# Local attention: the centring products in four 64x64 tiles of the array, a shorter root, and new orders of the work

## The diff under test

The centring products are no longer 128x128 with a block-diagonal matrix: each becomes four products of 64x64, one for each image (rows of the array) and each half of the patches (columns of the array), written to a bank of its own for each image. The 16 products of a unit are issued in two blocks of eight instead of four of four, and ScalarE squares a block image by image. The reciprocal root takes eleven steps instead of twelve (two Newton steps become one step of third order, its constant factor 0.375 moved into the weights), with at most one operand in PSUM in most of them. The orders on ScalarE, TensorE, VectorE and GpSimd are new; on VectorE the steps of the root are spread singly between the other instructions of the second unit of a pair, `weights` and `shift` are split into their parts, and the reciprocal of the denominators comes later. The diff, cut to the core (the new order on VectorE is left out):

```diff
-ROOT_STEPS = 3 * NEWTON + 1
+ROOT_FACTOR = 0.375
...
-        halves(1, self.k.w_q, lambda i: self.bank[1][64 * i:64 * i + 64, 0:64], C ** -0.5)
-        halves(2, self.k.w_proj, lambda i: self.bank[0][64 * i:64 * i + 64, 0:64])
+        halves(1, self.k.w_q, lambda i: self.bank[1][64 * i:64 * i + 64, 0:64], C ** -0.5 * ROOT_FACTOR)
+        halves(2, self.k.w_proj, lambda i: self.bank[0][64 * i:64 * i + 64, 0:64], ROOT_FACTOR)
...
-    ROOTING = ROOT_STEPS + 1
+    ROOTING = 10
...
-        root = t.sb("root", [P, 68])
+        root, product = t.sb("root", [P, 68]), t.sb("product", [P, 68])
...
-        x_bank = [t.ps(f"x_bank{i}", [P, 4, 2, 64]) for i in range(2)]
+        x_bank = [t.ps(f"x_bank{i}", [P, 8, 64]) for i in range(2)]
...
+        def patch_tile(slot, half, n, img, side):
+
+            i, j = n // 4, n % 4
+            return pixel[slot][64 * img:64 * img + 64, i, j // 2, half, 64 * side:64 * side + 64, j % 2]
 
...
+                        if pair_in(r + lag):
+                            features(r + lag, at(slot, lag), 1 - half)
                         if unit_in(u - 2):
                             sum_pixels(u - 2, half)
                             normalise(u - 2, half)
-                        if pair_in(r + lag):
-                            features(r + lag, at(slot, lag), 1 - half)
...
-                def square_pixels(r, slot, half, i):
-
-                    act.wait_ge(x_turned, 8 * r + 4 * half + i + 1)
-                    bank = x_bank[i % 2]
-                    if i == 0 and half == 0:
+                def square_pixels(r, slot, half, img, part):
+
+                    act.wait_ge(x_turned[img], 4 * r + 2 * half + part + 1)
+                    if part == 0 and half == 0:
                         wait(act, rooting, ROOTING * (r - 2) + 1)
-                    for j in range(4):
-                        for img in range(2):
-                            group = 16 * half + 4 * i + j
-                            last = act.activation(bank[:, j, img], bank[:, j, img], ACT.Square,
-                                                  accum_out=squares[slot % 2][:, group, img:img + 1])
-                    last.then_inc(summed_squares, 1)
+                    for n in range(8):
+                        group = 16 * half + 8 * part + n
+                        last = act.activation(x_bank[img][:, n], x_bank[img][:, n], ACT.Square,
+                                              accum_out=squares[slot % 2][:, group, img:img + 1])
+                    last.then_inc(summed_squares[img], 1)
...
                 def body(r, slot):
                     for half in range(2):
                         u, lag, nxt = 2 * r + half, 1 + half, at(slot, 1)
+                        ahead, other = at(slot, lag), 1 - half
+                        if pair_in(r - 1):
+                            normalise_text(r - 1, half)
+                        if half and pair_in(r + 1):
+                            patch_means(r + 1, nxt)
                         if pair_in(r + 2):
                             reorder(r + 2, at(slot, 2), half, 0)
                         if unit_in(u - 1):
                             exponential(u - 1)
-                        if half and pair_in(r + 1):
-                            patch_means(r + 1, nxt)
                         if pair_in(r + 2):
                             reorder(r + 2, at(slot, 2), half, 1)
                         if pair_in(r + lag):
-                            square_pixels(r + lag, at(slot, lag), 1 - half, 0)
+                            square_pixels(r + lag, ahead, other, 1, 0)
+                        if pair_in(r + lag):
+                            square_pixels(r + lag, ahead, other, 0, 0)
                         if pair_in(r + 2):
                             reorder(r + 2, at(slot, 2), half, 2)
-                        if pair_in(r + lag):
-                            square_pixels(r + lag, at(slot, lag), 1 - half, 1)
+                        if pair_in(r + 2):
+                            reorder(r + 2, at(slot, 2), half, 3)
                         if unit_in(u - 2):
                             turned(u - 2)
-                        if pair_in(r + 2):
-                            reorder(r + 2, at(slot, 2), half, 3)
                         if pair_in(r + lag):
-                            square_pixels(r + lag, at(slot, lag), 1 - half, 2)
+                            square_pixels(r + lag, ahead, other, 1, 1)
                         if half and pair_in(r + 1):
                             affine_means(r + 1)
-                        if pair_in(r + lag):
-                            square_pixels(r + lag, at(slot, lag), 1 - half, 3)
                         if half and pair_in(r + 1):
                             move_queries(r + 1, nxt)
-                        if pair_in(r - 1):
-                            normalise_text(r - 1, half)
+                        if pair_in(r + lag):
+                            square_pixels(r + lag, ahead, other, 0, 1)
                 over_pairs(body)
...
-                def turn_pixels(r, slot, half, i):
-
-                    pe.wait_ge(reordered, 8 * r + 4 * half + i + 1)
-                    wait(pe, summed_squares, 8 * r + 4 * half + i - 1)
-                    for j in range(4):
-                        last = pe.matmul(x_bank[i % 2][:, j].rearrange("p m c -> p (m c)"),
-                                         patches(slot, half, i, j), k.centre[:], start=True, stop=True)
-                    last.then_inc(x_turned, 1)
+                last = [None, None]
+
+                def tile_pair(banks, slot, half, n, weights):
+
+                    for img in range(2):
+                        block = slice(64 * img, 64 * img + 64)
+                        for side in range(2):
+                            last[img] = pe.matmul(banks[img][64 * side:64 * side + 64, n % 8], patch_tile(slot, half, n, img, side),
+                                                  weights[block, block], start=True, stop=True)
+
+                def turn_pixels(r, slot, half, part):
+
+                    pe.wait_ge(reordered, 8 * r + 4 * half + 2 * part + 2)
+                    for img in range(2):
+                        wait(pe, summed_squares[img], 4 * r + 2 * half + part)
+                    for n in range(8 * part, 8 * part + 8):
+                        tile_pair(x_bank, slot, half, n, k.centre)
+                    for img in range(2):
+                        last[img].then_inc(x_turned[img], 1)
...
                 def body(r, slot, halves=(0, 1)):
                     for half in halves:
                         u, lag, nxt = 2 * r + half, 1 + half, at(slot, 1)
-                        prev = slot if half else at(slot, -1)
-                        if pair_in(r + lag):
-                            turn_pixels(r + lag, at(slot, lag), 1 - half, 0)
+                        prev, other = slot if half else at(slot, -1), 1 - half
                         if unit_in(u):
                             keys(u, slot, half, 0)
+                        if unit_in(u):
                             keys(u, slot, half, 1)
                         if unit_in(u - 1):
-                            values(u - 1, prev, 1 - half, 0)
+                            values(u - 1, prev, other, 0)
                         if pair_in(r + lag):
-                            turn_pixels(r + lag, at(slot, lag), 1 - half, 1)
+                            turn_pixels(r + lag, at(slot, lag), other, 0)
                         if unit_in(u):
                             keys(u, slot, half, 2)
                         if unit_in(u - 1):
-                            values(u - 1, prev, 1 - half, 1)
+                            values(u - 1, prev, other, 1)
                         if unit_in(u):
                             keys(u, slot, half, 3)
                         if unit_in(u - 1):
-                            values(u - 1, prev, 1 - half, 2)
+                            values(u - 1, prev, other, 2)
                         if unit_in(u - 2):
                             turn(u - 2)
                         if pair_in(r + lag):
-                            turn_pixels(r + lag, at(slot, lag), 1 - half, 2)
+                            turn_pixels(r + lag, at(slot, lag), other, 1)
                         if unit_in(u - 2):
                             project(u - 2, at(slot, -1), half)
-                        if unit_in(u - 1):
-                            values(u - 1, prev, 1 - half, 3)
                         if half and pair_in(r + 1):
                             prepare_b(r + 1)
-                        if pair_in(r + lag):
-                            turn_pixels(r + lag, at(slot, lag), 1 - half, 3)
+                        if unit_in(u - 1):
+                            values(u - 1, prev, other, 3)
                         if half and pair_in(r + 1):
                             queries(r + 1)
                         if half == 0 and pair_in(r + 1):
...
```

(157 more changed lines are left out.)

## The computation

```python
def _L0_tok_ref(features, ln_q_w, ln_q_b, Wq, ln_kv_w, ln_kv_b, Wkv, proj_w, proj_b, conv_stride, num_heads):
    ...
    x = features.reshape(b, c, h, s, w, s)                       # s = 4
    reduce_feats = x.mean((3, 5)).reshape(b, c, hw).transpose(0, 2, 1)
    unf = x.transpose(0, 1, 2, 4, 3, 5).reshape(b, c, hw, n).transpose(0, 2, 3, 1)   # n = 16 pixels of a patch
    q = _ln(reduce_feats, ln_q_w, ln_q_b) @ Wq.T
    q = q.reshape(b, hw, num_heads, d).transpose(0, 2, 1, 3)     # 8 heads of 8
    kv = _ln(unf, ln_kv_w, ln_kv_b) @ Wkv.T
    kv = kv.reshape(b, hw, n, 2, num_heads, d).transpose(3, 0, 4, 1, 2, 5)
    k, v = (kv[0], kv[1])
    attn = jax.nn.softmax(jnp.einsum('bhpd,bhpnd->bhpn', q * scale, k), axis=-1)
    aggre = jnp.einsum('bhpn,bhpnd->bhpd', attn, v)
    aggre = aggre.transpose(0, 2, 1, 3).reshape(b, hw, c)
    return reduce_feats + aggre @ proj_w.T + proj_b
```

## Where the time went without the edit

| | |
|---|---|
| time, median of 3 runs | 1499.47 us (1499.3 to 1503.75) |
| profiled execution | 1498.42 us, its span 1496.4 us |
| TensorE matmul / weight load busy | 1411.2 us (94%) / 1308.6 us (87%) |
| VectorE / ScalarE / GpSimd busy | 1157.2 us (77%) / 1087.9 us (73%) / 804.5 us (54%) |
| centring products, L502 (matmul) | 2048 records, 292.2 us busy |
| squares of the centred pixels, L421 | 2048, 431.5 us busy |
| mean granted TensorE clock | 0.974 of full speed |

### Profiler output for the unedited kernel

The page is one execution under the profiler, slowest core; times in us unless marked ns, Lnnn a source line. Parts: engine busy times, 40 slices in busy tenths (PEclk is TensorE's granted clock), DMA queues, the critical chain, the costliest instruction groups (busy, mean ns, idle before and its releaser), DMA issues. The chain is left out here.

```text
span 1496.4 us, 42013 instructions
## 1 busy us (share of the span) xinstructions
PE 1411.2 (94%) x14511; PEld 1308.6 (87%) x14511; DVE 1157.2 (77%) x2532; ACT 1087.9 (73%) x5823; POOL 804.5 (54%) x767
## 2 busy tenths in 40 slices
PE   5899999999999999999999768889899999969998
PEld 4899999999999999999999658889799999955665
DVE  3889999999999999999999848564567777773554
ACT  6888888888888888888887154554567677754554
POOL 4387878787888888787878415220810100112221
PEclk7999999999999999999999979999999999988999
DMA  7322222222222222222220040040200000002444
GB/s 224 139 86 86 86 86 86 86 85 81 77 81 79 85 84 86 86 86 85 86 96 1 1 113 2 3 171 4 57 30 2 30 30 30 30 30 64 94 90 90
DMA packets 83909, 106.57 MB, mean 71 GB/s; under 512 B 70467, under 2 KB 73539, under 8 KB 74563
## 3 DMA queue, kind: packets, MB, share of 16 engines
q1 hardware_dynamic: 83426, 101.99, 21.9%
q10 hardware_dynamic: 288, 2.10, 0.4%
HBM read 87.30 MB, written 18.87 MB: 71 GB/s over the span
## 5 line engine op out<-in xcount | busy, mean ns | idle before, releaser
L421 ACT ACTIVATE x_bank<-x_bank 128x64 f32<-128x64 f32 x2048 | 431.5, 279 | 37.8 <-PE x_bank L502 37.7
L421 ACT ACTIVATION_READ_ACCUMULATOR x_bank<-x_bank 128x1 f32 x2048 | 404.5, 230 | 0.0
L359 POOL TENSOR_TENSOR wv<-wv 128x1024 f32<-128x1024 f32 (+2 forms) x192 | 279.7, 1457 | 147.8 <-DVE wv L671 137.8
L502 PE MATMUL x_bank<-centre,pixel 128*128 128x128 f32 x2048 | 292.2, 288 | 15.7 <-ACT x_bank L421 8.2
L537 PE MATMUL v_bank<-w_v,pixel 128*128 128x128 f32 x2048 | 294.8, 287 | 7.3 <-DVE wv L671 7.2
L502 PEld LDWEIGHTS x_bank<-centre,pixel 128*128 128x128 f32 x2048 | 269.7, 202 | 17.3 <-issue 16.5
L530 PE MATMUL k_bank<-w_k,pixel 128*128 128x128 f32 x2048 | 273.3, 282 | 3.8 <-DVE kq L634 3.8
L537 PEld LDWEIGHTS v_bank<-w_v,pixel 128*128 128x128 f32 x2048 | 263.0, 198 | 13.4 <-DVE wv L671 8.9
L530 PEld LDWEIGHTS k_bank<-w_k,pixel 128*128 128x128 f32 x2048 | 256.8, 197 | 4.4 <-DVE kq L634 4.4
L671 DVE TENSOR_TENSOR wv<-v_bank,weight 128x512 f32<-128x512 f32 x256 | 174.4, 681 | 53.7 <-PE v_bank L537 50.8
L409 ACT ACTIVATE pixel<-x_half 128x256 f32<-128x256 f32 x512 | 208.3, 487 | 6.5 <-DMA x_half<-in_x 6.4
(11 more groups left out here) (192 smaller groups left out, 2443.9 us busy)
## 6 DMA issues: line engine op xcount, KB each, us to landing
x_half<-in_x SPq DMA_DIRECT2D x62, 1024.0 KB, 5.0
tokens_buffer<-h_scratch SPq DMA_DIRECT2D x1, 6144.0 KB, 18.2
h_scratch<-tokens_buffer SPq DMA_DIRECT2D x6, 1024.0 KB, 4.2
res<-h_scratch SPq DMA_DIRECT2D x32, 192.0 KB, 2.7
out<-final SPq DMA_DIRECT2D x32, 192.0 KB, 2.3
h_scratch<-tokens_buffer SPq DMA_DIRECT2D x2, 2048.0 KB, 16.3
x_half<-in_x ACTq DMA_DIRECT2D x2, 1024.0 KB, 6.3
h_scratch<-in_txt SPq DMA_DIRECT2D x1, 2048.0 KB, 10.3
```

The costliest lines, as they stand in the source:

```text
L359: pool.tensor_tensor(s[:, 0:m], s[:, 0:m], s[:, m:2 * m], ALU.add).then_inc(agg_part, 1)
L421: last = act.activation(bank[:, j, img], bank[:, j, img], ACT.Square, accum_out=squares[slot % 2][:, group, img:img + 1])
L502: last = pe.matmul(x_bank[i % 2][:, j].rearrange("p m c -> p (m c)"), patches(slot, half, i, j), k.centre[:], start=True, stop=True)
```

## Forecast, written ahead of the run

TensorE was taken as the limit. Of 0.95 us freed a unit, VectorE's wait allows 0.78; the root adds 0.12, ScalarE's hold-ups take some: 0.6 us a unit, 39 us, giving 1460 us, range 1434 to 1507.

## On the chip

Change in run time: -2.7%.

The changed kernel takes 1461.73 us (1458.42 to 1462.99) against 1500.36 us before: a ratio of 0.973, 95% interval 0.971 to 0.9751, or 39 us faster. The profiled execution has a span of 1456.4 us.

What follows compares the result with a forecast made beforehand.

Steps and rivals of the forecast that it cites:

- The centring products: In each unit's centring on TensorE: 64x64 tiles at 0.020 us a record, about 2.8 us for 3.76, freeing 0.95 us.
- main step: VectorE's wait for value products, 44.5 us in 57 units, is what a faster TensorE can give; afterwards VectorE sets the pace.
- The slower way: Centring on TensorE: row tiles bring no overlap, 4.2 us for 3.76, 29 us in all, 1529 us; slower had chance 0.25.
- The term that was mis-sized: Reciprocal root on VectorE: eleven steps for twelve, one a pair at some 0.23 us, adds 0.12 us a unit.
- The cap of 0.78 us a unit: In the unit loop: of the 0.95 us of TensorE freed a unit, only VectorE's wait of 0.78 us can come through.
- ScalarE's blocks: ScalarE squares whole blocks from banks without a second buffer and will hold TensorE up at times; no separate size given.

## Afterwards

### Why the prediction was right, and where its reasons were not

The time was right: 1460 us was forecast and 1461.73 us measured, 0.6 us a unit forecast and 0.63 measured (39.5 us over 63 units). The account behind it was wrong in its main step, and that the sum came out so close is luck.

**Main cause.** Two engines held the loop before, each by itself: TensorE over the whole pair (busy 400.00 of 400 us), and VectorE in the one unit of each pair that computes the reciprocal root (14.04 us for that unit, of which 0.31 us waiting, against 11.31 us for the other). The change relieves both, and only both together pay in full. With the tiles kept and VectorE's old program put back the kernel took 1502.60 us, no gain; with the tiles taken out and the rest kept (the new orders of the other engines included) 1489.46 us, 11 us gained; with both 1461.73 us, 39 us gained.

**The centring products.** Forecast: 0.020 us a record and, with two ways into the tiles, 2.8 us a unit for 3.76. Measured: 0.0175 us a record and some 2.6 us, the ways out included (0.11 us each), which the forecast had put at nothing. The estimate was on the right side and cautious. The Trainium skill, page "TensorE: Matmul & The Clock Gate", part 3 on packing small matmuls, states that tiles in different rows and columns of the array work at the same time; the trace agrees, since four tiles bring a record every 0.0175 us where two column tiles bring one every 0.032 us.

**The slower way.** The prediction's fear was that tiles in different rows would not overlap, that a record would take the 0.032 us of two column tiles, and that the time would be 1529 us. The 0.0175 us a record rule it out.

**Where the step failed.** The prediction took VectorE's wait before its value products, 44.5 us in 57 units, 0.78 us a unit, as what a faster TensorE can give, until VectorE itself sets the pace. Of the 44.5 us the profile puts 41.9 to TensorE, 0.74 us a unit; that is close. But the mean is not room: in the pair of units looked at in the kernel before, 1.16 of the 1.47 us of waiting lay in the unit without a root, and the long unit had 0.31 us. With the tiles and the old program of VectorE, TensorE, now with time to spare, waited in the unit with the root instead (1.03 us for a weighing of values, 0.58 us for the normalised queries). The tiles were credited with nearly the whole gain; by themselves they bring none of it.

**The term that was mis-sized.** The root was counted as one step less, 0.12 us a unit, 8 us. The number of steps is worth little: with twelve steps in the new order the kernel took 1463.79 us, 2 us more, and in the old order the step more cost 5.7 us. In both, the other unit took back most or all of what the unit with the root had lost or gained. The new order of VectorE, which the prediction gave nothing, is worth 35 to 39 us once the tiles are in: with the eleven steps in the old order 1496.93 us, with twelve steps and the whole old program 1502.60 us. Three root steps in a row wait for each other and take 0.26 to 0.27 us each; a step with unrelated work behind it takes 0.13 us. With the same twelve steps the new order brought the unit with the root from 13.85 to 12.61 us; 0.84 of the 1.24 us lie in the steps themselves, which cost 2.42 us spread and 3.26 us in lumps. So a term that was left out was needed for most of the gain, and the term taken for nearly the whole was needed as well. The cap of 0.78 us a unit, set by the wrong reading, happened to lie near what VectorE's new order frees (1.24 us a pair, 0.62 us a unit): that is the luck in the sum.

**ScalarE's blocks.** The prediction let the single bank of each image hold up TensorE at times. The trace after shows no large wait of that kind: what TensorE waits for on ScalarE between 100 and 780 us is above all the normalised queries, 15.4 us in 28 pairs (waits: us in total, times, longest):

```profile
PE q_bank L538 <- ACT q_hatT L442: 15.4, 28, 0.6
```

**What stays open.** The new orders of TensorE, ScalarE and GpSimd were not tried apart from the rest. What paces the units without a root now (11.68 us) was not tested; VectorE does not, since work of 0.4 us added to it there, 32 times, cost 1.5 us in all. Nor is the loop simply paced by VectorE's time in the unit with the root: 0.4 us added ahead of the second of its four weighings of values cost 12.5 us in all, but a twelfth root step ahead of the third made the unit 0.27 us longer and cost about 2 us in all, since the other unit became 0.26 us shorter. Why is not shown.

### What to carry to other kernels

Where the work of a loop alternates, read waits and lengths for each kind of turn: a mean wait over unlike turns is no room if the turn that is long has none. An engine that is busy throughout and another that is full in every second turn can both be the limit, and taking away one alone then shows nothing, which says little against it. On VectorE, put unrelated instructions between short steps of a dependent chain before counting its steps.

### What the runs showed of the hardware

Behind a VectorE instruction of 68 columns the next one starts 0.13 to 0.15 us after it when it does not depend on it, and 0.26 to 0.27 us after it when it waits for its semaphore, though its own length is 0.22 to 0.24 us in both cases: an independent successor starts some 0.09 us before its end. The Trainium skill, page "VectorE: DVE Perf Modes", section "The DRAIN you can't avoid", states for a chain of eight copies that "the semaphore costs nothing extra here", and that "A next op that is not held starts earlier". The trace agrees with the second: the independent successor started some 0.09 us before the end. No run here repeats the copies; for these short instructions, each waiting for the one before, the first does not hold, and the measurement decides.

Four 64x64 tiles with f32 data sustain a product record each 0.0175 us (64 in 1.12 us, at a granted clock of 1.00), each with a weight load of its own. Going from full products into tiles cost 0.09 us, and coming back 0.11 us.
